# A two-layer transformer kernel: part of the channel transposes of the feed-forward part goes from TensorE to VectorE

**Profile.** The page is one execution under the profiler, slowest core; times in us unless marked ns, Lnnn a source line. Parts: engine busy times, 40 slices in busy tenths (PEclk is TensorE's granted clock), DMA queues, the critical chain, the costliest instruction groups (busy, mean ns, idle before and its releaser), DMA issues. The chain is left out here.

```text
span 2209.8 us, 68067 instructions
## 1 busy us (share of the span) xinstructions
PE 2125.4 (96%) x23773; PEld 1930.0 (87%) x23773; DVE 1638.6 (74%) x3594; ACT 1358.0 (61%) x3125; POOL 968.2 (44%) x1984
## 2 busy tenths in 40 slices
PE   5799999999999999999979999999998999999998
PEld 4689999999979888888858999999997899999997
DVE  7898888888877777777757777677776666666664
ACT  5788888888853333333339888888886433333331
POOL 3777777777743444444432333333333323233331
PEclk8899999999999999999989999999999999999999
DMA  8300000000010000000120000000000110111111
GB/s 276 102 20 21 18 20 18 18 20 18 22 25 23 23 11 21 21 21 21 35 65 13 19 19 16 19 16 18 16 18 22 33 44 22 43 43 43 43 40 36
DMA packets 63515, 74.08 MB, mean 34 GB/s; under 512 B 7136, under 2 KB 60264, under 8 KB 63412
## 3 DMA queue, kind: packets, MB, share of 16 engines
q1 hardware_dynamic: 62540, 71.22, 11.8%
q10 hardware_dynamic: 872, 1.48, 0.2%
HBM read 61.76 MB, written 10.91 MB: 33 GB/s over the span
## 5 line engine op out<-in xcount | busy, mean ns | idle before, releaser
L1257 ACT ACTIVATE l_hid<-at_qp,b 128x512 f32<-128x512 f32 x192 | 131.6, 685 | 383.3 <-PE at_qp L1458 383.3
L1016 DVE CAST l_h_hi<-l_hid 128x512 fp32r<-128x512 f32 x288 | 142.0, 493 | 250.9 <-ACT l_hid L1257 249.7
L208 POOL TENSOR_TENSOR rs<-ve,small 128x1 f32 (+1 forms) x192 | 139.3, 726 | 282.4 <-DVE ve L202 271.1
L1018 DVE TENSOR_TENSOR l_h_lo<-l_hid,l_h_hi 128x512 fp32r<-128x512 f32 x288 | 228.4, 793 | 9.9
L156 PE MATMUL at_qp<-wqkv_hi,l_x_hi 128*128 128x432 f32 x512 | 207.5, 405 | 12.9 <-ACT l_qk L1086 8.0
L781 POOL TENSOR_TENSOR l_x_lo<-l_xs,l_x_hi 128x256 fp32r<-128x256 f32 x128 | 93.5, 731 | 214.6 <-ACT l_x_rest L1062 214.4
L157 PE MATMUL at_qp<-wqkv_lo,l_x_hi 128*128 128x432 f32 x512 | 186.5, 364 | 0.0
L1357 PE MATMUL at_sp<-l_kT,l_qT 18*64 18x64 f32 x8192 | 178.5, 224 | 0.8 <-PE at_sp L1357 0.7
L1357 PEld LDWEIGHTS at_sp<-l_kT,l_qT 18*64 18x64 f32 x8192 | 142.9, 133 | 34.5 <-issue 27.6
L1471 PE MATMUL at_sp<-w_hi,l_h_lo 128*128 128x288 f32 x576 | 170.9, 297 | 0.0
L1469 PE MATMUL at_sp<-w_hi,l_h_hi 128*128 128x288 f32 x576 | 170.5, 296 | 0.0
(11 more groups left out here) (212 smaller groups left out, 6603.7 us busy)
## 6 DMA issues: line engine op xcount, KB each, us to landing
l_gate<-gate SPq DMA_DIRECT2D x256, 72.0 KB, 2.6
l_fgate<-gate SPq DMA_DIRECT2D x64, 288.0 KB, 4.3
x<-in_x SPq DMA_DIRECT2D x8, 1152.0 KB, 8.8
out_x<-x SPq DMA_DIRECT2D x16, 576.0 KB, 5.2
first_m_lo_raw<-in_mod_w SPq DMA_DIRECT2D x4, 864.0 KB
w_lo_raw<-in_fc_w SPq DMA_DIRECT2D x6, 432.0 KB, 6.2
w_lo_raw<-in_fc_w SPq DMA_DIRECT2D x4, 576.0 KB, 6.0
wqkv_rest<-qkv_rows SPq DMA_DIRECT2D x128, 6.8 KB
```

Source lines behind the costliest of these rows:

```text
L1018: dve.tensor_tensor(h_lo[:, m % 3, :], hid[:, m % 3, :], h_hi[:, m % 3, :], ALU.subtract).then_inc(f["hlo"], 1)
```

**Timings so far.**

| what | value |
|---|---|
| median of 3 runs | 2214.97 us (2214.94 to 2215.88) |
| the profiled execution: its time, its span | 2211.82 us, 2209.8 us |
| busy over the span: PE, DVE, ACT, POOL | 2125.4, 1638.6, 1358.0, 968.2 us |
| 800 to 1000 us (feed-forward, layer 0): PE, DVE, ACT, POOL busy | 198.18, 156.44, 76.26, 83.84 us |
| 1900 to 2100 us (feed-forward, layer 1): PE, DVE, ACT, POOL busy | 200.00, 130.36, 78.18, 62.11 us |
| granted TensorE clock in both stretches | 1.00 |

**Computes.**

```python
# x: (128, 64, 288) f32; cond: (128, 288). Layer 0, then layer 1 in the same way.
def layer(x, c):
    sh_msa, sc_msa, g_msa, sh_mlp, sc_mlp, g_mlp = split(silu(c) @ w_mod + b_mod, 6)
    h = layernorm(x) * (1 + sc_msa) + sh_msa
    x = x + g_msa * attention(h)          # 16 heads of 18, projection 288 -> 288
    # the feed-forward part, where the change acts
    h = layernorm(x) * (1 + sc_mlp) + sh_mlp
    return x + g_mlp * (gelu(h @ w1 + b1) @ w2 + b2)      # 288 -> 1152 -> 288
```

**Patch.** The transpose of the last 32 channels leaves TensorE for all groups but the first of each layer. VectorE copies each 32 by 32 block of xn turned into its place in fxs, in SBUF, at m = 0, 3, 5 (TURN_AT) and, for the first tile of the next group, at m = 7. Its multiply by scale is split in two (the 32 channels in SBUF, the 256 from PSUM). ScalarE normalises the first two tiles of the next group at m = 5 and 7 of this one, no longer at the start of its own block. The loop has one turn less, and two groups more are written out behind it.

```diff
+def first_channels_up(pe, out, tile, ident):
+
+    for c in range(2):
+        last = pe.transpose(out[:, c * P:(c + 1) * P], tile[:, c * P:(c + 1) * P], ident[:, :])
+    return last
+
+
+def rest_up(dve, out, tile, done):
+
+    for q in range(P // REST):
+        rows = slice(q * REST, (q + 1) * REST)
+        dve.transpose(out[0:REST, 2, rows], tile[rows, 2 * P:C]).then_inc(done, 1)
...
+        TURN_AT = (0, 3, 5)
...
@@ VectorE: group_scaled
-                    modulate(dve, fxs[j % 2], ftp, fscale, fshift, n, f["scaled"], f["xs"])
+                    if isinstance(i, int) and i == 0:
+                        modulate(dve, fxs[j % 2], ftp, fscale, fshift, n, f["scaled"], f["xs"])
+                        return
...
+                    dve.wait_ge(f["xr"], 4 * (n - GROUP + 1))
+                    dve.tensor_tensor(rest, rest, rows(fscale, 2, 3, REST), ALU.mult).then_inc(f["scaled"], 1)
+                    dve.tensor_tensor(whole[:, 0:2], up, rows(fscale, 0, 2, P), ALU.mult).then_inc(f["scaled"], 1)
+                    dve.wait_ge(f["scaled"], GROUP + 2 * (n - GROUP + 1))
+                    dve.tensor_tensor(whole, whole, rows(fshift, 0, 3, P), ALU.add).then_inc(f["xs"], 1)
...
+                def turned(n, j):
+
+                    dve.wait_ge(f["xn"], n + 1)
+                    dve.wait_ge(f["xlo"], 2 * (n - 1))
+                    rest_up(dve, fxs[j % 2], xn[j % 2], f["xr"])
...
                         if within(i, NG) and m in PREP:
                             group_scaled(i, PREP.index(m))
+                        if m in TURN_AT and within(i, NG):
+                            turned(GROUP * i + TURN_AT.index(m) + 1, TURN_AT.index(m) + 1)
+                        if m == MT - 2 and within(i + 1, NG):
+                            turned(GROUP * (i + 1), 0)
                         if l == 0 and within(i - 2, NG) and m in STAT:
                             statistics(dve, res, f, bn, mv, idle_dve, 4, GROUP * (i - 2) + STAT.index(m))
...
-                steps(dve, f_emit, F_FIRST, NG, F_EXTRA, start=1)
+                turned(GROUP, 0)
+                steps(dve, f_emit, F_FIRST, NG - 2, F_EXTRA + 2, start=1)
@@ ScalarE
                 def norm(n, j):
                     wait(act, f["xT"], n - 1)
+                    if not isinstance(n, int) or n >= GROUP + 2:
+                        act.wait_ge(f["xr"], 4 * (n - GROUP - 1))
...
-                    if within(i, NG):
-                        if isinstance(i, int) and i < 3:
-                            act.wait_ge(s["rs"], 2 * GROUP * (i + 1) if i == 1 else 2 * T)
-                        norm(GROUP * i, 0)
-                        norm(GROUP * i + 1, 1)
+                    if isinstance(i, int) and i == 1:
+                        act.wait_ge(s["rs"], 4 * GROUP)
+                        norm(GROUP, 0)
+                        norm(GROUP + 1, 1)
...
                             split(i, u, j)
-                            if j < GROUP - 2:
-                                norm(GROUP * i + j + 2, j)
+                            if isinstance(i, int) and i == 1 and j == GROUP - 2:
+                                act.wait_ge(s["rs"], 2 * T)
+                            if j < GROUP - 2 or within(i + 1, NG):
+                                norm(GROUP * i + j + 2, j % 2)
@@ TensorE
-                            channels_up(pe, ftp, xn[j % 2], ident).then_inc(f["xT"], 1)
-                steps(pe, f_emit, F_FIRST, NG, F_EXTRA, start=1)
+                            first_channels_up(pe, ftp, xn[j % 2], ident).then_inc(f["xT"], 1)
+                steps(pe, f_emit, F_FIRST, NG - 2, F_EXTRA + 2, start=1)
```

More of the change, by code:

```diff
@@ L651, in one_layer @@
         hot_in = k.sem("hot_in")
-        f = {n: k.sem("f_" + n) for n in ("xn", "xT", "scaled", "xs", "xhi", "xlo", "fc1", "gelu", "hhi", "hlo", "fc2", "fed", "upd", "x", "bn", "ve", "rs", "out")}
+        f = {n: k.sem("f_" + n) for n in ("xn", "xT", "xr", "scaled", "xs", "xhi", "xlo", "fc1", "gelu", "hhi", "hlo", "fc2", "fed", "upd", "x", "bn", "ve", "rs", "out")}
         fgate_in, b2_in = k.sem("f_gate_in"), k.sem("b2_in")
@@ L744, in _ @@
                 sp.wait_ge(s["proj"], T)
-                steps(sp, f_emit, F_FIRST, NG, F_EXTRA, start=1)
+                steps(sp, f_emit, F_FIRST, NG - 2, F_EXTRA + 2, start=1)
                 if l == 1:
@@ L842, in f_emit @@
                             factors(pool, res, f, GROUP * g + j)
-                steps(pool, f_emit, F_FIRST, NG, F_EXTRA, start=1)
+                steps(pool, f_emit, F_FIRST, NG - 2, F_EXTRA + 2, start=1)
             @block.vector
@@ L928, in group_scaled, with per_sequence, rows @@
                     wait(dve, f["xlo"], 2 * (n - 1))
-                    modulate(dve, fxs[j % 2], ftp, fscale, fshift, n, f["scaled"], f["xs"])
+                    if isinstance(i, int) and i == 0:
+                        modulate(dve, fxs[j % 2], ftp, fscale, fshift, n, f["scaled"], f["xs"])
+                        return
+                    def per_sequence(a):
+                        return a.rearrange("p c (b q) -> p c b q", b=SEQS)
+                    def rows(a, low, high, parts):
+                        return a[0:parts, low:high, ds(SEQS * n, SEQS)].unsqueeze(3).broadcast_to([parts, high - low, SEQS, L])
+                    whole, rest = per_sequence(fxs[j % 2][:, :, :]), per_sequence(fxs[j % 2][0:REST, 2:3, :])
+                    up = per_sequence(ftp[:, 0:2 * P].rearrange("p (c n) -> p c n", c=2))
+                    dve.wait_ge(f["xr"], 4 * (n - GROUP + 1))
[3 more added lines that the diff above has]
+                    dve.tensor_tensor(whole, whole, rows(fshift, 0, 3, P), ALU.add).then_inc(f["xs"], 1)
                 def emit(i, u):
@@ L1260, in f_emit @@
                             split(i, u, j)
-                            if j < GROUP - 2:
-                                norm(GROUP * i + j + 2, j)
+                            if isinstance(i, int) and i == 1 and j == GROUP - 2:
+                                act.wait_ge(s["rs"], 2 * T)
+                            if j < GROUP - 2 or within(i + 1, NG):
+                                norm(GROUP * i + j + 2, j % 2)
                         if l == 0 and isinstance(i, int) and i == NG:
                             n_weights(m)
-                steps(act, f_emit, F_FIRST, NG, F_EXTRA, start=1)
+                steps(act, f_emit, F_FIRST, NG - 2, F_EXTRA + 2, start=1)
             @block.tensor
```

**Effect.** New time over old: 1.0029, so close to no change.

| | before | after |
|---|---|---|
| median | 2217.05 us (11 runs, 2214.94 to 2221.12) | 2223.49 us (11 runs, 2219.73 to 2227.63) |
| ratio | | 1.0029, 95% interval 1.002 to 1.0039 |
| span of the profiled execution | 2209.8 us | 2221.7 us |
| start of ScalarE's first normalisation in attention, layer 0 | 47.1 us | 50.2 us |
| first L1457 (after: L1502), start of the feed-forward part, layer 0 | 638.42 us | 642.86 us |

The kernel became slower by 0.29%, about 6.4 us. The two profiled executions are 11.9 us apart, and the table splits that. Up to the feed-forward part of layer 0 they are 4.4 us apart, in code that the change leaves alone, 3.1 of them at the very start; that is the spread between executions. From the first L1457 to the first transpose of layer 1 the time went from 499.84 to 514.00 us, 14.2 us more. The attention part of layer 1 took the same.

A forecast was written before the change was run, and what follows sets the result against it. TensorE was taken to set the feed-forward time. Layer 1 gains 6.5 us, layer 0 gains 6.5 and gives back about 6.3, so 2215 - 6.5 = about 2209 us, range 2202 to 2217.

The forecast's parts named there:

- One loop turn less and more straight code I take for nothing: In the loop over the groups, one turn fewer and more code written out were taken to cost 0 us.
- TensorE's saving: Feed-forward part, both layers: one transpose of 0.11 us less per tile, 120 in all, 13 us; 6.5 us in layer 1.
- The loss at the end of a group of layer 0: At m = 7 the turn delays VectorE's statistics, so TensorE waits longer for GpSimd: about 14 x 0.45 = 6.3 us.
- The way to the other side: Turns of 0.25 us, not 0.12: layer 0 gives back 14 us against 13 gained, about 2218 us; chance of slower 0.11.
- VectorE pressed around the updates: Part of the slower case: VectorE short of time around the updates, helping bring the time to about 2218 us.
- the sooner tiles bring nothing: Normalised tiles that come sooner gain 0 us, since TensorE never waits for them in the steady groups.

**Why the prediction was wrong.**

**The main cause of the outcome: VectorE's loop over the groups of layer 0 had become too long to stay loaded.** At each of its four branches back VectorE loads its code again (20 instruction packets in the stretch from 790 to 1050 us, where the kernel before has none) and loses about 3 us. TensorE then waits 2.2 to 2.6 us for VectorE to read the last group's sums, and the four groups behind a branch took 33.8 to 34.3 us where the others took 31.0: 12.0 us in all. With the loop body halved (one group in it instead of two) and all else kept, the kernel took 2209.2 us against 2215.0 of the kernel before, a ratio of 0.997 where the change as made has 1.0029. The kernel before with a loop body twice as long (four groups for two), and nothing of the change, showed the same packets, five per branch back, and a stop of 3.1 to 3.2 us at each. Of the instructions that the profile shows on VectorE a pass holds 108 in the kernel before and 148 with the change, 74 with the halved body and 216 with the doubled one of the kernel before; the packets come with 148 and 216 and not with 74 and 108. Where between 108 and 148 the limit lies was not measured, and waits, branches and register steps are not in these counts.

The Trainium skill, "Runtime: NRT & Kernel Launch", section "Instruction fetch mechanics", says: "A taken branch whose target isn't in the current 2-page window forces a DMA fetch of the target page before execution can continue". This case's traces agree as far as they go: 20 packets over four branches back of the long body, and one in the whole stretch with the halved body, which branches back more often. How large the window is they do not show. The page concludes that full unrolling is preferable where possible; here a loop half as long was enough.

**The step that failed** was the sentence "One loop turn less and more straight code I take for nothing". It looked at the number of turns and at the code behind the loop, and not at what the body had gained: 32 block transposes, 8 multiplies and their waits in each pass. That term, put at nothing, was worth +12 to 13 us (12.0 from the groups, 13 from the ratios with and without the halved body) and turned a forecast of 6 us faster into 6.4 us slower.

**TensorE's saving was right.** I put a transpose at 0.11 us, 13 us in all. In layer 1, where TensorE waits for nobody, a group, from one start of VectorE's multiply to the next, went from 30.23 to 29.77 us on average, 0.46 for four transposes, and the part as a whole gained 6.5 us, as forecast.

**The loss at the end of a group of layer 0 was right in mechanism.** GpSimd's last low part stands behind a factor that waits for VectorE's statistics, and the turn of the next group's first tile (four block transposes) was put ahead of them. TensorE's wait grew from 0.31 to between 0.70 and 0.93 us, by 0.4 to 0.6 where 0.45 was forecast; with 0.46 us saved on transposes the groups without a branch back took 31.0 us against 30.8. That the size came out near is luck, since two errors hid each other: four block transposes took 0.92 us, not 0.5 (0.23 us from start to start, not 0.12), and they did not come through in full, since GpSimd went from the factor to the end of the low part in 2.20 us instead of 2.75. With the statistics ahead of the turn and the loop body halved, the wait fell to between 0.49 and 0.59 us and the kernel took 2201.9 us, against 2209.2 with the halved body alone.

**The way to the other side** was stated as slower turns, 2218 us. The block transposes were as slow as that (0.23 against the 0.25 supposed), yet with the loop body halved the kernel was still 0.3% faster. The added load, "VectorE pressed around the updates", made no wait for the update by itself. The reload in the kernel before, by itself, cost TensorE 0.1 to 0.2 us at a branch; the reload with the change cost it 3.0 (34.0 for 31.0 us). VectorE's idle time ahead of the update is nearly the same in both, 2.3 us in the kernel before and 2.0 to 2.2 with the change and a halved body. What differs is how long VectorE stops, 3.1 to 3.2 against 4.7 to 5.1 us. Why the reload stops it twice with the change and once without stays open.

**That the sooner tiles bring nothing** was not tried by itself; TensorE had no wait for them in the steady groups of either trace.

**What to carry to other kernels.**

When a change adds instructions to an engine's loop, count that engine's loop body too, not only its busy time: a body that has grown over what stays loaded can cost a stop at every branch back, on an engine that seems to have time to spare (VectorE was busy 78% of the time here). In a trace it is an idle time with no releaser at the same place of every pass, and instruction packets in the stretch where the loop runs; fewer groups per body is a cheap test and may be the cure. And a stop costs what the engine's idle time around it does not cover. A stop of 3.2 us with 2.3 us of idle time to set against it cost TensorE 0.2 us; stops of 4.9 us with about 2 cost it 3. With the statistics moved ahead of the turn, VectorE stopped as long but had only 1.2 us of idle time there, and TensorE's wait at the branch grew from 2.33 to 3.06 us.

**What the runs showed of the hardware that was not expected.**

- 32 by 32 f32 transposes on VectorE took 0.19 to 0.21 us each and started 0.23 us apart, twice the 0.12 us of its smallest arithmetic instructions.
- A wait of 2.33 us left TensorE's granted clock at 1.00, that is 2.4 GHz. A wait of 3.06 us at the same place, in the kernel with the statistics first, was followed by a stretch at 1.2 GHz (granted clock 0.93 over the 24.9 us behind the wait). The group took 35.56 us (788.14 to 823.70) for 33.99, its wait at the branch was 0.73 longer and its wait at the end 0.79 shorter, so the lower clock cost about 1.57 - 0.73 + 0.79 = 1.6 us. That and the longer waits at the branches (0.3 to 1.0 us more at each of the four) are why, in that profile, the shorter wait at the end of the groups brought nothing. In the medians moving the statistics brought 2.7 us with the long body and 7 with the halved one; how often the clock fell in the executions behind the median is not shown.
- A reload of VectorE's code took five packets of 8 KB on average, both with the change's body and with the longer one of the kernel before with four groups in it, but it stopped VectorE for 4.7 to 5.1 us in the first and for 3.1 to 3.2 in the second.
